# Gate and up weights of each expert tile loaded by sync into a ring of four

**Profiler page.** One profiled execution on the slowest core, in us unless ns is written; L12 is line 12 of the kernel. 1 busy time (PEld: TensorE's weight loads), 2 busy tenths in 40 slices (PEclk: granted clock), 3 DMA queues, 4 the chain that ended last, 5 costly groups with the idle time before them and its releaser, 6 DMA issues.

```text
span 1327.5 us, 19120 instructions
## 1 busy us (share of the span) xinstructions
PE 751.6 (57%) x4918; PEld 640.1 (48%) x4919; DVE 994.2 (75%) x1932; ACT 468.9 (35%) x894; POOL 775.1 (58%) x947
## 2 busy tenths in 40 slices
PE   6379999966809320394105840110305379999990
PEld 6379999963404220243003430010204369999990
DVE  4855555548479999899998999999986565555555
ACT  3644444422542530325322343210113464444430
POOL 2047777730079856987479863898640027777750
PEclk9989999987859665597656965555555579999995
DMA  8211111122100000000000000000003201111117
GB/s 317 64 29 47 47 47 48 45 76 76 32 2 14 0 0 0 17 0 0 0 0 1 0 0 0 0 0 0 0 0 159 94 14 48 47 47 48 47 35 192
DMA packets 48594, 53.00 MB, mean 40 GB/s; under 512 B 5528, under 2 KB 42784, under 8 KB 47776
## 3 DMA queue, kind: packets, MB, share of 16 engines
q1 hardware_dynamic: 39328, 33.57, 7.9%
q0 software_dynamic: 9216, 18.89, 4.8%
HBM read 35.66 MB, written 16.78 MB: 40 GB/s over the span
## 4 chain that ended last, share of the span: by engine, by line
DVE 49%; PE 40%; issue 5%; ACT 3%; DMA 2%; DVEq 0%; POOL 0%; SPq 0%; POOLq 0%; ACTq 0%; PEldq 0%
PE gate_up_ps L515 20%; PE xt_eo_ps L525 10%; DVE arena L1365 6%; DVE gate_up_ps L1371 5%; DVE arena L1323 4%; DVE arena L1352 4%; DVE xt_eo_ps L1360 3%; DVE arena L1276 3%; DVE arena L1355 2%; PE turn L455 2%; PE turn L565 2%; DVE arena L1302 2%; DVE arena L1300 2%; PE turn L473 2%; DVE arena L1231 2%
## 5 line engine op out<-in xcount | busy, mean ns | idle before, releaser
L515 PE MATMUL gate_up_ps<-arena 128*128 128x128 f32 x2304 | 284.8, 277 | 0.0
L515 PEld LDWEIGHTS gate_up_ps<-arena 128*128 128x128 f32 x2304 | 272.7, 194 | 0.0
L1497 POOL DMA_INDIRECT arena<-xn_dram,token_of x144 | 142.8, 992 | 185.6 <-DVE token_of L1107 140.8
L1506 POOL DMA_INDIRECT y_dram<-arena,dest_of x144 | 150.2, 1043 | 83.6 <-issue 51.0
L1620 POOL TENSOR_TENSOR arena<-states,arena 128x512 f32<-128x512 f32 x64 | 81.0, 1265 | 127.7 <-DVE arena L1323 122.3
L525 PE MATMUL xt_eo_ps<-arena 128*128 x1152 | 152.4, 275 | 1.3 <-DVE arena L1143 1.3
L1134 DVE TENSOR_TENSOR arena<-arena,gate_up_ps 128x512 f32<-128x512 f32 x144 | 99.1, 688 | 66.9 <-ACT arena L749 58.8
L749 ACT ACTIVATE arena<-gate_up_ps 128x512 f32<-128x512 f32 x144 | 86.0, 597 | 172.0 <-PE gate_up_ps L515 168.6
L525 PEld LDWEIGHTS xt_eo_ps<-arena 128*128 128x128 f32 x1152 | 140.2, 192 | 1.6 <-issue 1.6
L1149 DVE COPY arena<-arena 128x512 f32 x144 | 62.0, 431 | 87.3 <-issue 86.3
L627 PE MATMUL turn<-lc,arena 128*128 128x128 f32 x32 | 7.9, 425 | 211.0 <-DVEq L1390 211.0
(11 more groups left out here) (235 smaller groups left out, 1799.5 us busy)
## 6 DMA issues: line engine op xcount, KB each, us to landing
arena<-y_dram SPq DMA_DIRECT2D x16, 512.0 KB, 5.6
xn_dram<-arena SPq DMA_DIRECT2D x10, 512.0 KB, 3.2
arena<-gate_wt SPq DMA_DIRECT2D x2, 2048.0 KB, 8.9
arena<-up_wt SPq DMA_DIRECT2D x2, 2048.0 KB, 13.4
arena<-down_wt SPq DMA_DIRECT2D x2, 2048.0 KB, 18.5
arena<-xn_dram,token_of POOLq DMA_INDIRECT x144, 2.6
y_dram<-arena,dest_of POOLq DMA_INDIRECT x144, 2.3
X<-hidden SPq DMA_DIRECT2D x4, 512.0 KB, 7.1
```

Of the source, the lines that this page charges most:

```text
L515: last = pe.matmul(ps[:, k % 2, c * P:(c + 1) * P], weights[:, k % 2, c * P:(c + 1) * P], xsT[:, k % 2, :], start=True, stop=True)
L1497: pool.indirect_dma_start(out=rows[:, k, :], out_offset=None, in_=xn_dram, in_offset=bass.IndirectOffsetOnAxis(ap=token_of[:, j:j + 1], ax ...
L1506: pool.indirect_dma_start(out=y_dram, out_offset=bass.IndirectOffsetOnAxis(ap=dest_of[:, j:j + 1], axis=0), in_=eo[:, j % STORES, :], in_o ...
```

**Old kernel.**

- median of 3 runs: 1328.81 us (1325.83 to 1331.3)
- profiled execution, own time: 1329.35 us
- its span: 1327.5 us
- TensorE busy: 751.6 us (57%)
- VectorE busy: 994.2 us (75%)
- ScalarE busy: 468.9 us (35%)
- GpSimd busy: 775.1 us (58%)
- DMA: 53.00 MB, mean 40 GB/s
- share of the chain that ended last: DVE 49%, PE 40%

**Reference program.**

```python
def _L0_ffn_ref(x, router_w, gate_w, up_w, down_w):     # E=8 experts, I=512, top 2
    xf = x.reshape(-1, H)
    probs = jax.nn.softmax(xf @ router_w.T, axis=-1)
    topk_p, topk_i = jax.lax.top_k(probs, TOP_K)
    topk_p = topk_p / topk_p.sum(axis=-1, keepdims=True)
    def body(out, inputs):
        e, gw, uw, dw = inputs
        sel = topk_i == e
        mask = sel.any(axis=-1)
        w_tok = (topk_p * sel).sum(axis=-1)
        cnt = mask.sum().astype(xf.dtype)
        mean_w = jnp.where(cnt > 0, w_tok.sum() / jnp.maximum(cnt, 1.0), 0.0)
        h = jax.nn.silu(xf @ gw.T) * (xf @ uw.T)
        eo = h @ dw.T
        return out + mask[:, None].astype(xf.dtype) * eo * mean_w, None
    ...

x = x + 0.5 * _L0_ffn_ref(_layernorm(x), router_w, gate_w, up_w, down_w)
x = x + _L0_attn_ref(_layernorm(x), ...)
x = x + 0.5 * _L0_ffn_ref(_layernorm(x), router_w, gate_w, up_w, down_w)
```

**Modification.** The gate and up weights of all experts are no longer resident. Sync reads each tile's expert number, waits until the tile four back has been multiplied, and loads that expert's gate and up weights (512 KB, one DMA, 4 KB per partition) into one of four buffers, from which TensorE multiplies directly. The copies on ScalarE and VectorE and their lookups of the expert number go. The load at the head of each phase has only the down weights left. The two weight tensors come stacked from the host.

```diff
+WEIGHTS = 4
-X_CREDIT, UP_CREDIT, SILU_CREDIT, H_CREDIT, DOWN_CREDIT, EO_CREDIT = 1, 2, 2, 2, 2, 1
+X_CREDIT, UP_CREDIT, SILU_CREDIT, H_CREDIT, DOWN_CREDIT, EO_CREDIT = 1, WEIGHTS, 2, 2, 2, 1
...
-        gate_w = ffn.take(E * I).rearrange("p (e i) -> p e i", e=E)
-        up_w = ffn.take(E * I).rearrange("p (e i) -> p e i", e=E)
+        weights_now = ffn.take(WEIGHTS * 2 * I).rearrange("p (k s i) -> p k s i", k=WEIGHTS, s=2)
...
         def _(sp):
             def load_experts():
-                sp.dma_start(gate_w, gate_wt).then_inc(e_in, 16)
-                sp.dma_start(up_w, up_wt).then_inc(e_in, 16)
                 sp.dma_start(down_w, down_wt).then_inc(e_in, 16)
...
+                sp.wait_ge(slots_ready, phase + 1)
+                with sp.Fori(0, GATHER_LOOPS) as i:
+                    for k in range(R):
+                        e = sp.value_load(expert_of[0:1, ds(i * R + k, 1)], min_val=0, max_val=E - 1)
+                        sp.wait_ge(up_ready, phase * SLOT_TILES + i * R + k + 1)
+                        sp.dma_start(weights_now[:, k % WEIGHTS],
+                                     gate_up_wt[:, ds(e, 1)].rearrange("p a s i -> p (a s) i")).then_inc(
+                                         weights_in[k % WEIGHTS], 16)
...
             def gate_up(i, k):      # TensorE
-                    for weights, weights_ready_, ps, read, done in (
-                            (gate_now, gate_now_ready, gate_ps, silu_ready, gate_ready),
-                            (up_now, up_now_ready, up_ps, h_ready, up_ready)):
-                        pe.wait_ge(weights_ready_, j + 1)
+                    pe.wait_ge(weights_in[k % WEIGHTS],
+                               16 * (phase * SLOT_TILES // WEIGHTS + i * (R // WEIGHTS) + k // WEIGHTS + 1))
+                    for s, ps, read, done in ((0, gate_ps, silu_ready, gate_ready), (1, up_ps, h_ready, up_ready)):
                         pe.wait_ge(read, j + 1)
                         for c in range(CH):
-                            last = pe.matmul(ps[:, k % 2, c * P:(c + 1) * P], weights[:, k % 2, c * P:(c + 1) * P],
+                            last = pe.matmul(ps[:, k % 2, c * P:(c + 1) * P], weights_now[:, k % WEIGHTS, s, c * P:(c + 1) * P],
                                              xsT[:, k % 2, :], start=True, stop=True)
...
             def experts(phase):     # ScalarE
-                def place_gate(i, k):
-                    e = act.value_load(expert_of[0:1, ds(i * R + k, 1)], min_val=0, max_val=E - 1)
-                    act.wait_ge(up_ready, j0 + i * R + k + 1)
-                    act.activation(gate_now[:, k % 2, :], gate_w[:, ds(e, 1), :].rearrange("p a i -> p (a i)"),
-                                   ACT.Copy).then_inc(gate_now_ready, 1)
...
                 def copy_rows(i, k):   # VectorE
-                    dve.wait_ge(up_ready, j0 + i * R + k + 1)
+                    dve.wait_ge(up_ready, j0 + i * R + k + 1 + UP_CREDIT - 2)
                     dve.tensor_copy(xsT[:, k % 2, :], xt_ps[:, 0:P]).then_inc(xsT_ready, 1)
...
-                def place_up(i, k):
-                    e = dve.value_load(expert_of[0:1, ds(i * R + k, 1)], min_val=0, max_val=E - 1)
-                    dve.wait_ge(up_ready, j0 + i * R + k + 1)
-                    dve.tensor_copy(up_now[:, k % 2, :], up_w[:, ds(e, 1), :].rearrange("p a i -> p (a i)")).then_inc(
-                        up_now_ready, 1)
```

More of the change, by code:

```diff
@@ L152, in leave, with macaron_kernel @@
         self.k = k + rounds * per
-def macaron_kernel(nc, hidden, w_first, w_second, taps, tap_rows_in, bias_second, lane_consts, w_mem, w_vec, router_wt, gate_wt, up_wt, down_wt, out):
+def macaron_kernel(nc, hidden, w_first, w_second, taps, tap_rows_in, bias_second, lane_consts, w_mem, w_vec, router_wt, gate_up_wt, down_wt, out):
     ctx = ExitStack()
@@ L210, in macaron_kernel @@
         slot_rows = rxT_space[:, OH_BUFS * OH * SLOT_TILES:OH_BUFS * OH * SLOT_TILES + P]
-        gate_now = rxT_space[:, 0:2 * I].rearrange("p (k i) -> p k i", k=2)
-        up_now = rxT_space[:, 2 * I:4 * I].rearrange("p (k i) -> p k i", k=2)
         att = Space(0)
@@ L318, in macaron_kernel @@
                              "token_of_ready", "slots_ready"))
-        x_turned, xsT_ready, gate_now_ready, up_now_ready, gate_ready, up_ready, silu_ready, h_ready = (
-            sem(n) for n in ("x_turned", "xsT_ready", "gate_now_ready", "up_now_ready", "gate_ready", "up_ready",
+        weights_in = [sem(f"weights_in{k}") for k in range(WEIGHTS)]
+        x_turned, xsT_ready, gate_ready, up_ready, silu_ready, h_ready = (
+            sem(n) for n in ("x_turned", "xsT_ready", "gate_ready", "up_ready",
                              "silu_ready", "h_ready"))
@@ L494, in experts @@
                 j0 = phase * SLOT_TILES
-                pe.wait_ge(e_in, 48 * (phase + 1))
+                pe.wait_ge(e_in, 16 * (phase + 1))
                 pe.wait_ge(slots_ready, phase + 1)
@@ L749, in gate_silu @@
                     act.activation(silu[:, k % 2, :], gate_ps[:, k % 2, :], ACT.Silu).then_inc(silu_ready, 1)
-                def place_gate(i, k):
-                    e = act.value_load(expert_of[0:1, ds(i * R + k, 1)], min_val=0, max_val=E - 1)
-                    act.wait_ge(up_ready, j0 + i * R + k + 1)
-                    act.activation(gate_now[:, k % 2, :], gate_w[:, ds(e, 1), :].rearrange("p a i -> p (a i)"),
-                                   ACT.Copy).then_inc(gate_now_ready, 1)
                 def body(i, last=False):
                     for k in range(R):
-                        if not last or k + 2 < R:
-                            place_gate(i, k + 2)
                         if not last or k + 1 < R:
                             gate_silu(i, k + 1)
-                act.wait_ge(e_in, 48 * (phase + 1))
+                act.wait_ge(e_in, 16 * (phase + 1))
                 act.wait_ge(slots_ready, phase + 1)
-                place_gate(0, 0)
-                place_gate(0, 1)
                 gate_silu(0, 0)
@@ L1154, in body @@
                         if not last or k + 2 < R:
-                            place_up(i, k + 2)
                             copy_rows(i, k + 2)
@@ L1159, in body @@
                         copy_out(i, k)
-                dve.wait_ge(e_in, 48 * (phase + 1))
+                dve.wait_ge(e_in, 16 * (phase + 1))
                 dve.wait_ge(slots_ready, phase + 1)
                 for k in range(2):
-                    place_up(0, k)
                     copy_rows(0, k)
@@ L1702 @@
         "router_wt": x["L0_ffn_router_w"].T,
-        "gate_wt": x["L0_ffn_gate_w"].transpose(2, 0, 1),
-        "up_wt": x["L0_ffn_up_w"].transpose(2, 0, 1),
+        "gate_up_wt": np.stack([x["L0_ffn_gate_w"], x["L0_ffn_up_w"]], 1).transpose(3, 0, 1, 2),
         "down_wt": x["L0_ffn_down_w"].reshape(E, D, CH, P).transpose(3, 0, 2, 1),
```

**Predicted.** The prediction took TensorE to pace the expert phases, at 2.79 us a tile, with the 144 tiles keeping their 402 us. Only 2.4 us at the two phase starts came off, for 1326.5 us, between 1319 and 1345.

**Effect.** Run time stayed within half a per cent, up by 0.22%.

The changed kernel takes 1332.05 us (median of 15 runs, 1329.6 to 1333.45) against 1328.81 us before (15 runs, 1325.83 to 1331.3): a ratio of 1.0022, with a 95% interval of 1.0015 to 1.003. That is about 3 us slower. The profiled execution has a span of 1329.0 us, against 1327.5 us.

A forecast was written before the change was run, and what follows sets the result against it.

The forecast's parts named there:

- likeliest class, within 0.5%: Whole kernel: a time within 0.5% of before, given a chance of 0.68, against 0.12 for faster and 0.20 for slower.
- the copies lay in TensorE's slack: Expert phases: TensorE needs 2.79 us per tile, so removing VectorE and ScalarE copies gains nothing; 144 tiles keep 402 us.
- the loads keep up in the steady state: Steady state: a tile's transfers take some 1.7 of 2.79 us, loads start 8.4 us ahead, so no new wait.
- The strongest way to the slower side: Every tile: loads come only every 3.2 us, TensorE waits 0.41 us on 144 tiles, 59 us, 1388 us; slower had 0.20.
- the new loads should not be late for it: Phase start: the first weight loads should be in time for the first copy of rows, with over 5 us available.
- The 5 us of lead: Phase start: expert numbers are written ahead of the 76.39 us row, leaving sync over 5 us for the first load.
- 2.4 us for the lookup and copy ahead of the first rows: Start of each phase: without VectorE's lookup and weight copy, rows are copied about 1.2 us earlier, twice: 2.4 us gained.

**Why the forecast of a small gain came out as a small loss.**

**The main cause.** The ring asks for four tiles' weights, 2 MB, as soon as the expert numbers are there, and they are still moving when GpSimd issues the first gathers of rows; the first product needs two gathers landed. In the trace the DMA share from 76 to 82 us was 0.93, against 0.09 before, and the first gather took 5.47 us to land, against a median of 2.6 us before; from its issue to the transpose that waits for it, it was 5.72 us against 3.14 us. From the token list to the first gate product it went from 6.25 to 8.14 us in the first phase and from 5.84 to 7.89 us in the second: 3.9 us, beside the 3.2 us between the medians. With the same four loads added to the kernel before, into memory that nobody reads, it took 1333.75 us against 1329.2 us. With the changed kernel's loads of tiles 1 to 3 held until the rows of the first two tiles had landed, it took 1329.02 us. With a ring of eight, which asks for 4 MB at that point, it took 1334.93 us. So the cause is shown from both sides: put in alone, it makes the loss; taken out, the loss is gone. The prediction's time range and its likeliest class, within 0.5%, held, but the way the time moved did not: a gain of 2.4 us was forecast.

The Trainium skill, in "DMA: Bandwidth & Descriptors", section "Issuing engines are not separate DMA queues", says that transfers started by sync, scalar or GpSimd end up on the same 16 engines and interleave. The trace agrees: with sync's loads under way, the first gather issued by GpSimd took 5.47 us to land, about double the 2.6 us of the median before. Its first packet began 3.2 us after the issue, against 1.9 us before, while a single packet took no longer; in what order the engines took the packets of loads and gathers stays open.

**Right: the copies lay in TensorE's slack.** The prediction held that a tile takes 2.79 us of TensorE and that taking copies off VectorE and ScalarE is worth nothing per tile. After the change TensorE was busy for 185.00 of 185 us, with the same 1660 matmuls, while VectorE fell from 106 to 79 us and ScalarE from 82 to 40 us.

**Right: the loads keep up in the steady state.** All transfers of a tile were estimated at 1.7 us of engine time in 2.79 us, a share of 0.61; the trace has 0.76, so some 2.1 us, and still no wait. The strongest way to the slower side, as the prediction gave it, was a wait of 0.41 us on every tile, 59 us in all. No tile of the steady state waited. The slower side came by another way.

**Wrong: what the new loads do to the start of a phase.** This is the step that failed. Of the first copy of rows the prediction said only that "the new loads should not be late for it". The sentence itself is true of the changed kernel; its first weights were there in time, and the chain has no wait for them. But the question was put to the weights alone. The prediction counted gather, scatter and weights together for the steady state, and did not ask what the first loads do to the first gather, which starts while they move and has no tile ahead of it to hide behind. The 5 us of lead that it counted as safety for the loads are the time in which the first gathers run. So the delay of the gather stood in the sum at nothing. In the traces the start of a phase is 8.14 and 7.89 us long in the changed kernel, and 5.38 and 5.29 us with the loads of tiles 1 to 3 held: 5.4 us over both phases for the loads, against a gain of 1.4 us from the rest of the change (6.25 and 5.84 us before).

**Wrong in size: 2.4 us for the lookup and copy ahead of the first rows.** The prediction took VectorE's work, a lookup of the expert number and a copy of the first up weights, as all of the delay. With the rows copied ahead of that work in the kernel before, the starts were 0.83 and 0.60 us shorter in the trace, 1.4 us in place of 2.4, since the gathers were right behind: in the first phase the second tile's, issued 1.5 us after the first and 2.53 us long, in the second phase the first tile's, 2.60 us long. The time was 1328.1 against 1329.2 us, which the interval (0.9986 to 1.0004) does not tell from zero. And in the changed kernel even this gain stayed hidden behind the slower gather.

**What the holding back did not give.** Holding the loads of tiles 1 to 3 until the rows of the first two tiles had landed shortened the starts to 5.38 and 5.29 us, below before, and yet the time, 1329.02 us, equalled before: in the first phase the second tile's load, now issued only at 82.21 us, took 3.71 us, and TensorE idled 0.86 us for it; in the second phase it idled 0.58 us. The two come to the 1.4 us by which the starts were shorter than before. Whether two early loads in place of one would give this back was not tried.

**What to carry to other kernels.**

A ring that fills as early as it can is not free where another transfer is about to start whose latency is on the path; look at the start of a stage apart from its steady state, and ask of every transfer in that window when it lands, not only of the new one. Prefetch there what the first step needs, and let the rest of the ring fill after the transfer that the start waits for has landed, but early enough for the second step. Of this last, the runs show only that the second tile's load came too late when it waited for the gathers; no run here beat the kernel before clear of the noise. And where the pacing engine shows 100% busy, taking work off the others can move only the ends of the stage.

**What the runs showed that was not expected.**

TensorE's clock blurred the loss in the profiled executions. Its granted clock fell from 1.00 to 0.50, from the upper of its two levels (2.4 GHz) to the lower (1.2 GHz), while TensorE had little to do ahead of each phase (0.45 us of work from 76 to 80 us in the kernel before), and came back only after the products had begun. In the first phase the kernel before began its first products 6.25 us after the token list and the changed one 8.14 us after it, so 1.9 us later. But in the kernel before the clock came back 5.8 us after the first product began (83.55 to 89.4 us), in the changed one 2.9 us after it (84.66 to 87.6 us), so that the second tile's products still took 3.00 us before, against 1.95 us after. Windows of before, then of after (us from the span's start; length; busy time of TensorE, its weight loads, VectorE, ScalarE and GpSimd with the number of records; granted clock, DMA share, GB/s):

```profile
86.00:88.00 2.00, 2.00 (x11) 2.00 (x11) 0.69 (x1) 0.75 (x2) 1.46 (x2) 0.50 0.19 47
88.00:90.00 2.00, 2.00 (x14) 2.00 (x13) 0.81 (x2) 0.60 (x1) 1.40 (x2) 0.65 0.21 51
```

```profile
86.00:88.00 2.00, 2.00 (x13) 2.00 (x12) 0.00 (x0) 1.15 (x1) 1.43 (x2) 0.61 0.19 51
88.00:90.00 2.00, 2.00 (x20) 2.00 (x19) 0.89 (x2) 1.33 (x3) 1.66 (x2) 1.00 0.49 86
```

So from the token list to the last down products of that phase the changed kernel took only 0.6 us longer than the kernel before (210.07 against 209.51 us), although its start was 1.9 us longer. In the second phase the clock came back 2.7 us after the first product before and 3.5 us after it in the changed kernel, and there the difference grew from 2.1 us at the start to 2.4 us (210.03 against 207.68 us). Why the clock came back later in the first phase of the kernel before was not examined.
